# Moving twelve attention slots from behind the last expert tile into the later half of the expert loop

**Profile.** One profiled execution on the slowest core, in us unless ns is written; L12 is line 12 of the kernel. 1 busy time (PEld: TensorE's weight loads), 2 busy tenths in 40 slices (PEclk: granted clock), 3 DMA queues, 4 the chain that ended last, 5 costly groups with the idle time before them and its releaser, 6 DMA issues.

```text
span 577.7 us, 8154 instructions
## 1 busy us (share of the span) xinstructions
PE 507.4 (88%) x2333; PEld 332.7 (58%) x2333; DVE 298.3 (52%) x933; ACT 184.2 (32%) x430; POOL 155.3 (27%) x172
## 2 busy tenths in 40 slices
PE   2998789899999999999999999999968599889970
PEld 2645356566666566666666665666626544678850
DVE  6789134444444445454445444453359657724545
ACT  1143312122333423333334334333342145104420
POOL 6022313223222222232222222211200000576550
PEclk9989679999999999999999999999976889999995
DMA  8610103422343224313413311110062620243226
GB/s 282 210 61 0 47 18 134 141 76 96 134 137 129 90 78 137 125 45 125 135 39 133 130 39 34 37 28 21 20 228 85 235 72 0 65 106 87 83 83 218
DMA packets 23000, 56.92 MB, mean 99 GB/s; under 512 B 4592, under 2 KB 11120, under 8 KB 22960
## 3 DMA queue, kind: packets, MB, share of 16 engines
q1 hardware_dynamic: 15760, 37.78, 19.4%
q0 software_dynamic: 6720, 18.36, 10.7%
q10 hardware_dynamic: 480, 0.26, 0.2%
HBM read 43.93 MB, written 12.45 MB: 98 GB/s over the span
## 4 chain that ended last, share of the span: by engine, by line
PE 80%; DVE 12%; issue 4%; DMA 2%; ACT 1%; POOL 0%; SPq 0%; DVEq 0%; POOLq 0%; ACTq 0%
PE ps L1223 26%; PE ps L1241 15%; PE ps L1232 4%; PE ps L1284 3%; PE ps L1110 3%; PE ps L1255 3%; PE ps L1274 3%; PE ps L1339 2%; DVE acc L881 2%; PE ps L1063 2%; PE ps L1209 2%; PE ps L1124 2%; PE ps L1331 2%; PE ps L1385 1%; PE ps L1056 1%
## 5 line engine op out<-in xcount | busy, mean ns | idle before, releaser
L1223 PE MATMUL ps<-m0wug,xgT 128*128 x376 | 165.2, 563 | 9.6 <-issue 9.1
L945 DVE CUSTOM_DVE_ANT_0 xT<-ps,mask_qk 128x128 f32<-128x128 f32 (+3 forms) x128 | 62.3, 487 | 107.4 <-PE ps L1255 107.3
L536 POOL DMA_INDIRECT m0y<-vf,m0dest x47 | 49.8, 1059 | 188.8 <-DVE vf L938 188.8
L1223 PEld LDWEIGHTS ps<-m0wug,xgT 128*128 128x128 f32 x376 | 66.7, 194 | 55.4 <-issue 54.1
L648 ACT ACTIVATE pT<-ps 128x512 f32<-128x512 f32 (+3 forms) x128 | 56.0, 442 | 125.8 <-PE ps L1274 125.7
L1241 PE MATMUL ps<-m0wd,hT 112*128 x376 | 91.2, 385 | 2.0 <-issue 1.8
L1241 PEld LDWEIGHTS ps<-m0wd,hT 112*128 112x128 f32 x376 | 68.4, 189 | 18.7 <-issue 10.1
L522 POOL DMA_INDIRECT xg<-m0x,m0ids x47 | 45.6, 969 | 87.6 <-PE ps L1209 74.8
L621 ACT ACTIVATE work<-ps 128x448 f32<-128x448 f32 x47 | 25.6, 545 | 62.4 <-PE ps L1223 62.4
L938 DVE COPY vf<-ps 128x256 f32<-128x256 f32 x47 | 20.0, 425 | 49.4 <-PE ps L1241 49.4
L626 ACT COPY hT<-ps 112x512 f32<-112x512 f32 x47 | 27.5, 586 | 52.6 <-PE ps L1232 52.0
(11 more groups left out here) (247 smaller groups left out, 693.9 us busy)
## 6 DMA issues: line engine op xcount, KB each, us to landing
m0wug<-in_wug SPq DMA_DIRECT2D x16, 896.0 KB, 4.9
m0wd<-in_wd SPq DMA_DIRECT2D x16, 448.0 KB, 6.0
m0wug<-m0y SPq DMA_DIRECT2D x8, 512.0 KB, 4.4
m0wug<-in_wug SPq DMA_DIRECT2D x1, 2048.0 KB, 9.5
pT<-m1y SPq DMA_DIRECT2D x8, 256.0 KB, 4.8
acc<-in_x SPq DMA_DIRECT2D x2, 512.0 KB, 4.2
m0x<-xn SPq DMA_DIRECT2D x1, 1024.0 KB, 8.8
m1x<-xn SPq DMA_DIRECT2D x1, 1024.0 KB, 4.7
```

The lines of the kernel that those rows point to most:

```text
L536: pool.indirect_dma_start(out=m.y_dram, out_offset=bass.IndirectOffsetOnAxis(ap=m.dest[:, n:n + 1], axis=0), in_=ysb[:, n % YBUF, :], in_o ...
L945: nc.vector.tensor_tensor_reduce(xT[:, 0, 0:L], ps[:, 0, 0:L], mask_qk[:, S - L:S], 1.0, NEG, ALU.add, ALU.max, rowmax[:, g, i:i + 1]).the ...
L1223: last = mm_(ps[:, bank, 0:m.H], xgT[:, t % 2, c, :], m.wug[:, bass.ds(slot, 1), c, part, :].rearrange("p a n -> p (a n)"), start=c == 0, ...
```

**Starting point.**

| what | value |
| --- | --- |
| median of 3 executions | 578.72 us (576.79 to 578.86) |
| the profiled execution: time, span in the profile | 579.69 us, 577.7 us |
| TensorE (PE) busy | 507.4 us, 88% of the span |
| VectorE (DVE) busy | 298.3 us, 52% |
| ScalarE (ACT) busy | 184.2 us, 32% |
| GpSimd (POOL) busy | 155.3 us, 27% |
| score matmul (L1255), mean duration | 365 ns |
| score reduction on VectorE (L945), mean duration | 487 ns |
| back loads of the results (m0wug<-m0y), issue to landing | 4.4 us median of 8 |
| granted TensorE clock, share of full speed | 1.00 from 380 to 420 us, 0.53 from 430 to 435, 0.50 from 435 to 440, 0.61 from 440 to 445 |

**Task.**

```python
x = L0_attn_x                       # (2, 512, 256)
xn = _layernorm(x)
x = x + _L0_attn_ref(xn, ...) + _L0_ffn_ref(xn, ...)
xn = _layernorm(x)
x = x + _L1_attn_ref(xn, ...) + _L1_ffn_ref(xn, ...)

def _L0_attn_ref(x, Wq, Wk, Wv, Wo):        # 16 heads of 16, 4 key/value heads
    scores = einsum('bqkgd,bskd->bkgqs', q, k) * scale
    scores = where(causal, finfo.min, scores)
    attn = softmax(scores, axis=-1)
    return einsum('bkgqs,bskd->bqkgd', attn, v).reshape(B, S, 256) @ Wo

def _L0_ffn_ref(x, W_up, W_gate, W_down, gate_inp):   # E, K, H = 16, 4, 448
    topv, topi = top_k(xf @ gate_inp.T, K)
    w = softmax(topv)
    h = silu(einsum('nc,ehc->neh', xf, W_gate)) * einsum('nc,ehc->neh', xf, W_up)
    return einsum('neh,ech,ne->nc', h, W_down, dense_w)
...
```

**Patch.** The loop takes one slot more behind the transposes of a tile (`turn`) in rounds 23, 25, ..., 45, and also in round 47, which has no transposes any more. Twelve slots so move into tiles ahead of the last `down`, and 19 instead of 32 are left behind the loop. The `add` items are spread by the number of the slots that are left: before, the first followed slot 15 of 32 and the first three stood ahead of the last `out`; after, the first follows slot 13 of 19, behind the last `out`. Every instruction is the same as before; only the order differs.

```diff
@@ -116,9 +116,10 @@
                 slot.append(("neg", step + 1))
             rest.append(slot)
     items = [("rows", 0)]
-    along = (1, 1, 1, 0)
     taken = 0
     for t in range(m.tiles + 1):
+
+        along = (1, 1, 1, 1 if t > 22 and t % 2 else 0)
         for n, piece in enumerate((([("gate", t)] if t < m.tiles else []) + ([("rows", t + 1)] if t + 1 < m.tiles else []),
                                    [("up", t), ("hidden", t)] if t < m.tiles else [],
                                    [("down", t - 1)] if t else [],
```

**Outcome.** New time over old: 1.016, so slower.

The changed kernel takes 586.97 us (median, 581.31 to 589.26) against 578.69 us of the kernel before (576.79 to 578.86): the ratio on record is 1.016 (the quotient of the two medians is 1.014) with a 95% interval from 1.0106 to 1.0214, so it is slower by more than the noise. The forecast of 579.0 us, with a range from 576.0 to 582.2, missed it. The profiled execution took 587.19 us with a span of 585.2 us, 7.5 us more than the span before.

What follows compares the result with a forecast made beforehand. The prediction took TensorE to bound the loop and VectorE the stretch behind it. The loop's +5.6 us and the tail's -5.3 us summed to about +0.3 us, giving 579.0 us, range 576.0 to 582.2.

Steps and rivals of the forecast that it cites:

- TensorE is the limit in the loop, VectorE behind it: In the loop TensorE limits, 97 to 99% busy; behind it VectorE limits, with the adds ending at 445.8 us.
- The tail shrinks from 29.1 to 23.8 us, by 5.3: Behind the last down: 7.0 us of remaining attention plus 16.8 us of adds make 23.8 us, 5.3 less.
- The twelve slots cost 5.6 us in the loop, because durations overlap to six tenths: In the loop: durations sum to 9.1 us, but a score costs 0.22 us for 0.365, so about 5.6 us.
- The way to slower: whole durations, or a wait for VectorE's reduction of the score just ahead, 582.5 us: In the loop: moved slots cost whole durations or wait for VectorE, 3.8 us more, 582.5 us; chance of slower 0.22.
- Nothing added for the longer wait before the second layernorm: Ahead of the second layernorm: TensorE waits longer, at a low clock as it does now; no time added.

**Why the prediction missed.**

The main cause, outright: each moved slot was put directly ahead of two register loads that TensorE must make before the next tile's gate matmuls. In the eight slots that carry a score, that score may start only when VectorE has read what stands in the one bank for scores, and the loads behind it start late: in five of the eight, gate starts 1.50 to 1.52 us after the held score, and TensorE is idle 0.50 to 1.19 us ahead of each of the eight gates, 7.5 us in all. Ahead of the gates behind the last four slots, which carry no score, it is not idle. With the same moved slots and only those loads made earlier, the kernel took 576.58 us, against 576.71 of the kernel before (ratio 0.9994, 0.9953 to 1.0035), where the changed kernel had taken 586.97 (ratio 1.016).

- *TensorE is the limit in the loop, VectorE behind it.* Right (TensorE was busy 97.5% of the time from the result of tile 22 to that of tile 46, before). The adds end later because the last down ends 10.6 us later (427.25 instead of 416.68).
- *The tail shrinks from 29.1 to 23.8 us, by 5.3.* Right: 24.2 us, by 4.9. The adds stand in one run behind the last out, with 0.41 and 0.21 us of waits for the loads of the results.
- *The twelve slots cost 5.6 us in the loop, because durations overlap to six tenths.* This is the step that failed: the loop's later half grew by 13.1 us. As a price of the slots' work alone the figure was good. With the register loads early both with and without the moved slots, the twelve cost 5.9 us (176.3 against 170.4 us), which is still more than the tail gives back. The other 7.2 us are the loads (they take 8.7 us out when made early behind the moved slots, and 1.5 us without them), which the sum had no term for: the price of a slot was read from the pace of tiles whose slots all stand behind long matmuls, and was applied to a place with no such cover. In the profile before, the signature was there once, 0.92 us of "issue" ahead of gate behind a transpose held by VectorE.
- *The way to slower: whole durations, or a wait for VectorE's reduction of the score just ahead, 582.5 us.* It named the held score, but priced only the wait itself. In the changed kernel scores wait for the reduction 0.4 us in all in that stretch; what follows the held score costs 6.2 us more than before ahead of gate and up. With the slot moved ahead of the transposes, the score waited 2.5 us, gate 6.8, and the kernel took 587.58 us, ratio 1.0198 (1.0125 to 1.0272): no better place.
- *Nothing added for the longer wait before the second layernorm.* TensorE idles 14.3 us there instead of 5.2. Behind it, the router and the query matmuls took 16.1 us instead of 14.0, at a granted clock of 0.65 instead of 0.76 (full speed is 2.4 GHz, the lower level 1.2 GHz). That is the 1.9 us behind the adds. But the kernel with moved slots and early loads idled 14.8 us there too and took 14.1 us at 0.76, so the longer idle time does not by itself cost this; why the clock rose later in one execution stays open.

Twelve pairs of register loads added to the kernel before lengthened its loop by 14.2 us, 1.18 us a pair; added to the changed kernel they lengthened TensorE's waits by 15.2 us, 1.27 us a pair. The Trainium skill, in "DMA: Bandwidth & Descriptors", section "Latency and other measured facts", puts the floor of a `tensor_load` at about 600 ns; if each of these loads is one, two make an estimate of 1.2 us, and both traces agree. The Trainium skill's "Advanced Engine Details and Errata", section "Sequencer Loop", says that engine instructions are pushed into a queue, and that more of them can be read and queued while a control instruction is carried out. The trace agrees with a cover of that kind, queued matmuls running while the loads are made: in the kernel before there are only 1.8 us of such waits at the gates and ups of 23 tiles. That the loads do not start while the score ahead of them is still held is what the runs show by themselves, in the 1.50 to 1.52 us from held score to gate. How deep the queue is was not tried.

**What to carry to other kernels.**

Before filler work is moved in an instruction stream, look at what the engine's own sequencer has to do behind the new place: here register loads were hidden while matmuls were queued ahead of them (0.6 us of waits left), and showed behind a filler that waited on another engine (8.0 us). Put such loads behind the longest matmuls that come before, and price a moved piece by a spot of the trace with the same neighbours, not by the mean pace. Time that the profile calls "issue", at the same distance each time after an instruction that had waited for another engine, was the mark of it here. Whether an instruction was held is read from the releasing engine's row, as the profile puts no wait down to it where the engine was still busy.

**What the runs showed that was not expected.**

- Two register loads of TensorE, 1.18 to 1.27 us a pair when uncovered, are longer than four transposes (0.60 us). In the kernel before, the queued work hid one pair almost wholly (1.8 us of waits in the stretch) and of a second pair nearly nothing (14.0 us).
- The distance from a held instruction to gate was nearly the same in three kernels: 1.50 to 1.52 us with nothing between (five places in the changed kernel), 1.65 us with four transposes between in the kernel before, and 1.64 to 1.78 us (six places) with the slots moved ahead of the transposes. The exceptions are places where the score was not held (1.17 and 0.90 us, and 1.45 us with the slots moved) and one place in each of these two kernels where more matmuls stand between.
- That VectorE's reading holds the score was seen in six of the eight places: the score starts 0.05 to 0.06 us after the read of the bank has ended. The profile puts idle time down to it in two of them only (0.23 and 0.18 us), as TensorE was still busy in the others. A kernel with a second bank for the scores, which would test it by an edit, was not tried, since all eight banks are in use.
- With its loads doubled, the changed kernel lost 9.9 us in its loop to longer matmuls besides the waits: the granted clock fell below 1.00 behind five idle stretches of TensorE of 2.2 to 2.9 us. It did not fall behind three others of 1.96 to 2.42 us, and in the kernel with the slots ahead of the transposes it fell once behind waits of 0.61 and 0.96 us, so what brings it down stays open. In the changed kernel as it is, it stayed at 1.00 in the loop.
